# The next batch's first scores issued inside the last feed-forward products

**Profile.** How to read it: one execution, slowest core, us unless ns; L and a number is a source line. 1 busy time by engine, 2 the same in 40 slices (tenths; PEclk the granted TensorE clock), 3 DMA queues, 4 the chain that set the end, 5 groups by cost and what they waited for, 6 DMA issues and landing times.

```text
span 1402.2 us, 23484 instructions
## 1 busy us (share of the span) xinstructions
PE 1209.3 (86%) x6684; PEld 443.9 (32%) x6684; DVE 1107.2 (79%) x2054; ACT 921.9 (66%) x1527; POOL 422.6 (30%) x399
## 2 busy tenths in 40 slices
PE   5635769999999899999999899998999899869958
PEld 2201311344224432344224431344224431233224
DVE  7297869887898869887898869887898879983246
ACT  5553769664985669664985669664985679645713
POOL 4289374510253114510253114510353101100210
PEclk9857879999999999999999999999999999889979
DMA  8710231102112221102112221102112210001000
GB/s 296 217 60 8 54 83 52 28 20 69 54 47 46 47 78 47 29 18 69 54 46 46 47 78 46 39 17 68 46 47 45 47 61 1 1 1 61 1 0 30
DMA packets 35475, 73.73 MB, mean 53 GB/s; under 512 B 7952, under 2 KB 7952, under 8 KB 34832
## 3 DMA queue, kind: packets, MB, share of 16 engines
q1 hardware_dynamic: 35344, 72.13, 17.9%
HBM read 38.39 MB, written 8.39 MB: 33 GB/s over the span
## 4 chain that ended last, share of the span: by engine, by line
PE 52%; DVE 26%; ACT 9%; issue 9%; POOL 1%; SPq 1%; DMA 1%; DVEq 1%; ACTq 0%; POOLq 0%
PE b_ps L1251 11%; DVE stat L920 7%; DVE nmax L915 5%; PE o_ps L1449 5%; PE o_ps L1251 5%; ACT region L750 5%; PE z_ps L1251 4%; PE o_ps L1291 4%; PE b_ps L1278 4%; PE a_ps L1272 4%; ACT etile L733 3%; PE b_ps L1428 2%; PE z_ps L1449 2%; PE b_ps L1439 2%; PE z_ps L1302 2%
## 5 line engine op out<-in xcount | busy, mean ns | idle before, releaser
L733 ACT ACTIVATE etile<-a_ps,nmax 128x512 f32<-128x512 f32 x512 | 369.6, 733 | 143.1 <-DVE nmax L915 143.0
L915 DVE TENSOR_REDUCE nmax<-a_ps 128x1 f32<-128x512 f32 x512 | 346.3, 678 | 59.6 <-PE a_ps L1272 55.8
L750 ACT ACTIVATE region<-b_ps,inv2t 128x512 f32<-128x512 f32 x512 | 353.3, 758 | 57.8 <-PE b_ps L1278 29.0
L920 DVE BATCH_NORM_STATS2 stat<-etile 128x6 f32<-128x512 f32 x512 | 348.2, 682 | 6.8 <-ACT etile L733 6.8
L1272 PE MATMUL a_ps<-kst,qst 96*128 96x512 f16 x512 | 204.3, 403 | 61.4 <-ACT etile L733 46.5
L1278 PE MATMUL b_ps<-qst,kst 97*128 97x512 f16 x512 | 196.0, 393 | 23.6 <-ACT region L750 16.5
L1291 PE MATMUL o_ps<-region,vbuf 128*32 128x512 f32 x1024 | 140.2, 620 | 8.2 <-ACT region L750 6.3
L1278 PEld LDWEIGHTS b_ps<-qst,kst 97*128 97x128 f16 x512 | 49.3, 97 | 302.2 <-ACT region L750 279.9
L1302 PE MATMUL z_ps<-region,ones 128*32 128x512 f32 x1024 | 137.1, 608 | 8.4 <-DVE region L939 8.4
L653 POOL TENSOR_TENSOR region<-region 128x512 f16<-128x512 f32 x64 | 76.6, 1197 | 219.3 <-ACT region L783 219.1
L609 POOL TENSOR_TENSOR region<-region 128x512 f32<-128x512 f32 x32 | 40.9, 1277 | 312.8 <-DVE region L946 312.8
(11 more groups left out here) (278 smaller groups left out, 1961.4 us busy)
## 6 DMA issues: line engine op xcount, KB each, us to landing
kst<-region SPq DMA_DIRECT2D x96, 128.0 KB, 2.3
qst<-region SPq DMA_DIRECT2D x96, 128.0 KB, 2.3
xres<-in_x_dram SPq DMA_DIRECT2D x8, 1024.0 KB, 6.5
out_dram<-xres SPq DMA_DIRECT2D x32, 256.0 KB, 2.1
cin<-in_ctxT_dram SPq DMA_DIRECT2D x30, 256.0 KB, 2.7
cin<-in_x_dram SPq DMA_DIRECT2D x28, 256.0 KB, 2.7
kst<-in_f1T_dram SPq DMA_DIRECT2D x2, 1024.0 KB, 12.7
qst<-in_f2T_dram SPq DMA_DIRECT2D x2, 1024.0 KB, 10.7
```

The lines of the kernel that those rows point to most:

```text
L733: nc.scalar.activation(etile[:, k % E_SLOTS, :], a_ps[k % A_BANKS][:, :], ACT.Exp, bias=nmax[:, slot_of(n), t:t + 1], scale=1.0).then_inc( ...
L750: nc.scalar.activation(probs[:, s % 2, g, :], b_ps[g % 2][:, :], ACT.Exp, scale=inv2t[:, slot:slot + 1]).then_inc(b_exp, 1)
L915: vec.tensor_reduce(nmax[:, slot_of(k // T), k % T:k % T + 1], a_ps[k % A_BANKS][:, :], AX.X, ALU.max, negate=True).then_inc(a_max, 1)
L920: vec.bn_stats(stat[:, slot_of(k // T) * T + k % T, :], etile[:, k % E_SLOTS, :]).then_inc(a_stat, 1)
```

**Starting point.**

| | before |
|---|---|
| time, median of 3 (lowest to highest) | 1405.53 us (1403.91 to 1407.44) |
| profiled execution: its own time / its span | 1404.38 us / 1402.2 us |
| TensorE busy in the span | 1209.3 us (86%) |
| VectorE busy | 1107.2 us (79%) |
| ScalarE busy | 921.9 us (66%) |
| GpSimd busy | 422.6 us (30%) |
| mean granted TensorE clock | 0.939 |
| chain that ended last | PE 52%, DVE 26%, ACT 9%, issue 9% |

**Reference program.**

```python
x = x + tanh(g_xattn) * attention(layernorm(x), ctx, ctx)
x = x + tanh(g_ffn) * ffn(layernorm(x))

# attention, for each batch and head (512 x 512 scores)
qk = Q @ K.T; scores = qk / sqrt(dk)
feats = [mean(scores), mean of row maxima, mean variance of softmax(scores) rows]
log_t = clip(w3 . gelu(w2 . gelu(w1 . feats)))        # one temperature a head
out = softmax(qk / (2 * exp(log_t))) @ V;  out = out @ Wo.T

# ffn
h = gelu(quant(x) @ ternary(w1).T)                     # 512 x 2048
y = quant(h) @ ternary(w2).T
```

**Modification.**

- TensorE: batch i's second scores of set 0 (four `b` tiles) and batch i + 1's first four `a` tiles leave the head of the next turn. They are issued in three parts: two of each after `turn(3)` and ahead of `down(2)`, one of each ahead of `down(3)`, one of each half-way through `down(3)`. The first part waits until the two `b_ps` banks are free, which means that both halves of `turn(3)` have been copied out.
- VectorE: the divisor is made behind the copy of `turn(3)`, with the maxima of `a` tiles 0 and 1, all ahead of the result of `down(2)`; maxima 2 and 3 come ahead of the result of `down(3)`.
- The two halves of `probs` change places, so that set 0 is written where the rounded hidden row lay and not where `down(3)` still reads its left operand.
- ScalarE's order of work stays the same.

```diff
--- before.py
+++ after.py
@@ -56,6 +56,7 @@
 X_STATS_AT = (8, 13)
 NORM_AT = ((0, 3), (1, 0), (1, 2))
 A_BANKS, E_SLOTS, E_LATE, S_LATE = 4, 3, 1, 2
+EARLY = A_BANKS
 assert all(sets + sum(dense) == H * T for sets, dense in (A_PLAN_0, A_PLAN, A_PLAN_7))
 
 LINKS_NORM, LINKS_W, LINKS_M, LINKS_F = 3 * C, 6, 11, 5 * T
@@ -747,7 +748,7 @@
                     act_waits.wait_ge(inv2t_done, nth(b, 1, 1))
                 if g == 0:
                     act_waits.wait_ge(set_used, nth(b, SETS, s - 1))
-                nc.scalar.activation(probs[:, s % 2, g, :], b_ps[g % 2][:, :], ACT.Exp,
+                nc.scalar.activation(probs[:, (s + 1) % 2, g, :], b_ps[g % 2][:, :], ACT.Exp,
                                      scale=inv2t[:, slot:slot + 1]).then_inc(b_exp, 1)
 
             def body(i, par):
@@ -919,9 +920,10 @@
                 dve_waits.wait_ge(a_exp, nth(b, H * T, k + 1))
                 vec.bn_stats(stat[:, slot_of(k // T) * T + k % T, :], etile[:, k % E_SLOTS, :]).then_inc(a_stat, 1)
 
-            def tile_a(b, k):
-
-                row_max(b, k)
+            def tile_a(b, k, looked=False):
+
+                if not looked:
+                    row_max(b, k)
                 if k >= S_LATE:
                     row_stat(b, k - S_LATE)
 
@@ -1042,6 +1044,14 @@
                                   ALU.add, ALU.min).then_inc(mm_free[bank_n], 1)
                 dve_waits.wait_ge(mm_free[bank_n], before + 1)
                 vec.tensor_scalar(logt[:, :], logt[:, :], LOG_T_MIN, None, ALU.max).then_inc(logt_done, 1)
+
+            def divisor(i):
+                dve_waits.wait_ge(expt_done, nth(i, 1, 1))
+                vec.tensor_scalar(inv2t[:, :], expt[:, :], 0.5 / QSCALE, None, ALU.mult).then_inc(inv2t_done, 1)
+
+            def early_max(i, tiles):
+                for k in tiles if stages(i)[0] else ():
+                    row_max(i, k)
 
             def turned_xq(i):
                 for t in range(0, T, 2):
@@ -1145,7 +1155,7 @@
                 for s in range(SETS):
                     for g in range(G4):
                         if has_a and g in set_tiles(i, s):
-                            tile_a(i, set_tiles(i, s)[g])
+                            tile_a(i, set_tiles(i, s)[g], has_b and set_tiles(i, s)[g] < EARLY)
                         if has_b and (s % T, g) in NORM_AT and s >= T:
                             normalise(i - 1, s // T - 1, NORM_AT.index((s % T, g)))
                     if has_p and has_b and s in X_STATS_AT:
@@ -1207,16 +1217,20 @@
                             scale_h(i, t + 1)
                             quantise_h(i, t + 1)
                         turned_h(i, t, has_p)
+                        if t == T - 1 and has_a:
+                            divisor(i)
+                            early_max(i + 1, (0, 1))
                         if t > 0:
                             result(i, t - 1)
                     if has_a and t == 2:
                         temperature(i)
+                if has_a and not has_b:
+                    divisor(i)
+                    early_max(i + 1, (0, 1))
+                if has_a:
+                    early_max(i + 1, (2, 3))
                 if has_b:
                     result(i, T - 1)
-                if has_a:
-                    dve_waits.wait_ge(expt_done, nth(i, 1, 1))
-                    vec.tensor_scalar(inv2t[:, :], expt[:, :], 0.5 / QSCALE, None, ALU.mult) \
-                        .then_inc(inv2t_done, 1)
 
             iterations(dve, dve_waits, body)
 
@@ -1289,7 +1303,7 @@
                 for g in range(G4):
                     n = G4 * G + g
                     ins = mat(o_ps[g * DK:(g + 1) * DK, :], vbuf[par][:, k, n * DK:(n + 1) * DK],
-                              probs[:, s % 2, g, :], start=k == 0, stop=k == T - 1)
+                              probs[:, (s + 1) % 2, g, :], start=k == 0, stop=k == T - 1)
                 if k == T - 1:
                     ins.then_inc(o_full, 1)
 
@@ -1299,24 +1313,21 @@
                 if k == 0 and G > 0:
                     pe_waits.wait_ge(z_out, nth(b, C, G))
                 for g in range(G4):
-                    ins = mat(z_ps[g * DK:(g + 1) * DK, :], ones32[:, 0:DK], probs[:, s % 2, g, :],
+                    ins = mat(z_ps[g * DK:(g + 1) * DK, :], ones32[:, 0:DK], probs[:, (s + 1) % 2, g, :],
                               start=k == 0, stop=k == T - 1)
                 ins.then_inc(set_used, 1)
 
             def body(i, par):
                 has_a, has_b, has_p = stages(i)
                 first, second = (isinstance(i, int) and i == n for n in (-1, 0))
-                if has_a:
+                if has_a and not has_b:
                     pe_waits.wait_ge(qst_in, (i + 1) * (16 * 3 * G4))
                     pe_waits.wait_ge(kst_in, (i + 1) * (16 * 3 * G4))
-                if has_b:
-                    pe_waits.wait_ge(mrow_in, i * 16)
-                    rested(i, has_p, b_ps)
                 for s in range(SETS):
                     for g in range(G4):
-                        if has_b:
+                        if has_b and s > 0:
                             score_b(i - 1, 1 - par, s, g)
-                        if has_a and g in set_tiles(i, s) and not (second and set_tiles(i, s)[g] < A_HEAD):
+                        if has_a and g in set_tiles(i, s) and not (second and set_tiles(i, s)[g] < A_HEAD) and not (has_b and set_tiles(i, s)[g] < EARLY):
                             score_a(i, par, set_tiles(i, s)[g])
                         if has_b:
                             if s > 0 and g == 1:
@@ -1440,12 +1451,26 @@
                                                       ident16[:, :])
                         ins.then_inc(mm_full[bank_n], 1)
 
+                def early(part):
+                    if part == 0:
+                        pe_waits.wait_ge(mrow_in, (i + 1) * 16)
+                        rested(i + 1, stages(i + 1)[2], b_ps)
+                        if stages(i + 1)[0]:
+                            pe_waits.wait_ge(qst_in, (i + 2) * (16 * 3 * G4))
+                            pe_waits.wait_ge(kst_in, (i + 2) * (16 * 3 * G4))
+                    for g in ((0, 1), (2,), (3,))[part]:
+                        score_b(i, par, 0, g)
+                        if stages(i + 1)[0]:
+                            score_a(i + 1, 1 - par, g)
+
                 def down(t):
                     drained(i, f"turn{t}", 0)
                     drained(i, f"turn{t}", 1)
                     bank_n = take(i, f"down{t}")
                     pe_waits.stand()
                     for k in range(KC):
+                        if t == T - 1 and k == KC // 2 and has_a:
+                            early(2)
                         ins = mat(mm_ps[bank_n][:, :], hT[t % 2][:, k, :], f2[:, k, :], start=k == 0, stop=k == KC - 1)
                     ins.then_inc(mm_full[bank_n], 1)
 
@@ -1459,6 +1484,8 @@
                 for t in range(T):
                     if has_b:
                         turn(t)
+                        if t == T - 1 and has_a:
+                            early(0)
                         if t > 0:
                             down(t - 1)
                         if t + 2 < T:
@@ -1488,8 +1515,14 @@
                         bank_n = take(i, "M", 3)
                         mat(mm_ps[bank_n][:, 0:H], w3s[:, :], hid2[:, :], start=True, stop=True) \
                             .then_inc(mm_full[bank_n], 1)
+                if has_a and not has_b:
+                    early(0)
+                if has_a:
+                    early(1)
                 if has_b:
                     down(T - 1)
+                elif has_a:
+                    early(2)
 
             iterations(pe, pe_waits, body)
```

**Outcome.** The kernel needs nearly the same time, 0.49% less.

The changed kernel took 1399.09 us (median of 6 runs, 1396.11 to 1401.26) against 1406.26 us for the kernel before (6 runs, 1403.44 to 1407.44). The ratio is 0.9951, 95% interval 0.9936 to 0.9966: 6.9 us less. The profiled execution took 1399.59 us, its span 1397.5 us (before 1402.2 us), at a mean granted clock of 0.945 (before 0.939).

The account below looks back on a forecast made before the run. The prediction took ScalarE, waiting for the divisor at the turn between batches, as the bound. A likeliest gain of 0.9 us per turn, over seven turns with products and one without, gave about 6.5 us: 1399 us, range 1391 to 1406.

Parts of the forecast that it names:

- ScalarE waits 5.75 us for the divisor and is what the kernel waits for: At the turn between batches, ScalarE sets the pace, standing 5.75 us after expt until VectorE makes the divisor.
- a hole for the drain of turn 3: Before the early scores TensorE must see turn 3 drained, so it idles about 0.9 us.
- 0.4 to 2 us a turn from earlier work, likeliest 0.9, 6.5 us in all: At each turn between batches, earlier exponentials save 0.4 to 2 us, likeliest 0.9; about 6.5 us over all turns.
- The floor of 0.4 us: In the second set, ScalarE keeps at least 0.4 us although the first value products wait for the last result.
- four maxima ahead shorten later waits for maxima: VectorE enters the sets with four maxima, 2.7 us, already made, which can shorten ScalarE's 5.6 us of waits for maxima.
- The way to slower that was named: TensorE paces the first sets, paying the 0.9 us hole whole, values stalling: 1412.5 us; slower by over 0.3%: chance 0.08.
- overlap term: At the turns between batches, work that starts earlier saves about 6.5 us in all.

**Why the total was right and its parts were not.**

**The main cause.** The change took 6.9 us off (ratio 0.9951, 0.9936 to 0.9966). The larger part of it, 4.6 us by the run that shows it best, is not work that starts earlier but TensorE's clock. Call head the time from expt, ScalarE's last step ahead of the divisor, to the third set's first exponential; there are eight, numbered 0 to 7, and head 0, behind the start-up, is left out here. Before, TensorE waited for exponentials between its first scores there, 0.88 to 1.64 us from one start to the next at the longest, and in four of the seven heads (1, 2, 5 and 7) its granted clock then stood at 0.50 for 3.4 us. With six unread products a turn put into those waits of the kernel before, and nothing else, the stretches were gone and the kernel took 1400.48 us, ratio 0.9967 (0.9954 to 0.998): 4.6 us of gain, with the first exponentials waiting 5.75 us for the divisor as before. The four heads became 0.68 to 1.59 us shorter, the other three moved by 0.07 us at most. In the changed kernel none of the seven heads has such a stretch. The executions without a profile agree by their mean granted clock: 0.934 to 0.941 before, 0.947 to 0.950 with the products, 0.944 to 0.949 in the changed kernel. The divisor alone, made behind the copy of turn 3, gave the whole of the measured gain, 0.9954 (0.9941 to 0.9968), and its profile has no such stretch either; TensorE's wait there was 0.50 us where it was 1.07. With the six products on top it stayed at 0.9956. That the shorter waits are how the divisor keeps the clock up is argued from this and was not isolated. The early scores and maxima add nothing that six runs can tell.

**Step: ScalarE waits 5.75 us for the divisor and is what the kernel waits for.** Half right. Moving the divisor alone brought 6.5 us. But ScalarE waited for two things: the first exponential could start only 5.17 us behind expt even with the divisor ready, as its score came no earlier, so the divisor's own worth was 0.58 us, and head 3, with no stretch on either side, became shorter by just that (12.64 to 12.06 us). And with the six products the kernel gained 4.6 us while ScalarE's wait stayed as it was.

**Step: a hole for the drain of turn 3.** Right in kind, too small: 0.9 us forecast, 1.20 us measured. The sum behind it was short too: 0.9 us and eight scores of 0.22 us make 2.7 us, where 2.5 us were added to the end of the last products (665.6 to 668.1), and the timeline puts that end at 662.19 + 3.62 = 665.81. So the second set started 8.21 us behind expt and not 7.55.

**Step: 0.4 to 2 us a turn from earlier work, likeliest 0.9, 6.5 us in all.** This is the step that failed. In heads with no half-speed stretch on either side the change gave 0.19 us (head 3), took 0.70 us (head 4, behind the loop's jump) and gave 0.79 us (head 6). Against the kernel with the six products, which has no stretches either, heads 1, 3 and 5 were 0.26 us shorter and all eight heads together 2.9 us, 1.6 us of them in head 0, where both run at half speed in part. The floor of 0.4 us was wrong because the first value products wait for the last result: forecast at 8.45 us behind expt, they stood at 8.72, and before at 8.77. With the first part moved out of the way of the drain, heads 1, 3 and 5 fell from 12.45 to 11.08 us, which shows that TensorE's hole and not ScalarE held them.

**Step: four maxima ahead shorten later waits for maxima.** Wrong: 5.6 us before, 5.9 us after in the same 72 us. Their worth is another one: with the second scores early but first scores and maxima late, the kernel took 1409.17 us, ratio 1.0023, since the first exponential of the new batch then waits 2.50 us for its maximum.

**The way to slower that was named** (TensorE sets the pace, the hole is paid whole, the values wait for the late result; eight times 0.9 us, which on 1405.53 is 1412.7 and not 1412.5) was right in its parts: taking the hole away gave 1.37 us in heads 1, 3 and 5, and the value products do wait for the last result. It did not make the kernel slower, because TensorE had stood in these heads before the change too, waiting for exponentials (1.07 us at one time): head 3 is 0.19 us shorter even with the hole. What did cost time is something that was not named. In head 4, behind the loop's jump, the changed kernel is 0.70 us slower than the kernel before; TensorE stands there 1.11 us with nothing to wait for that the profile shows. With the first part moved into down 2 such stalls are 1.70 and 1.80 us, and heads 2 and 4 are 15.43 and 16.54 us against 13.50 and 13.29 us with the divisor alone.

**What the prediction did not have** is the clock: it knew it as a mean (0.939) and had no term for it. That its 6.5 us met the measured 6.9 us is chance: a mis-sized overlap term stood in for a clock term that was missing.

**What stays open.** The heads with a half-speed stretch are counted in one profiled execution of each kernel; for the others only the mean granted clock is known, which holds all half-speed time and not the heads' alone. How the 6.9 us divide between clock and earlier work in the changed kernel is therefore an estimate from single heads, and the 4.6 us have an interval from 2.8 to 6.5 us. A higher granted clock is not a faster kernel by itself: with the second scores early alone it was 0.941 to 0.949 at 1409.17 us, with the first part in down 2 it was 0.940 to 0.945 at 1397.81 us. The stalls behind the jump were not isolated by a run of their own. The trace's DMA records hold eight packets of the two instruction queues between 501.8 and 516.4 us, around head 2 of the changed kernel, and two in the same stretch of head 3; the kernel before has nine around its own head 2, so they did not come with the change. By the Trainium skill, "Runtime: NRT & Kernel Launch", "Instruction fetch mechanics", a taken branch to code outside the pages at hand waits until it has been fetched; these packets agree with it, but no run here took the jump away.

**What to carry to other kernels.**

Ask for the granted clock of just the stretch that a change touches: where TensorE works in bursts with waits between them (here 0.88 to 1.64 us from one start to the next), filling or shortening the waits can be worth more than anything that starts earlier, and a few unread products are a cheap test of it. Try the smallest part of a change alone before the whole: here one moved VectorE instruction gave all that the rearranged scores gave. Work that is moved ahead of a place has to be moved with all that it feeds in the same engine's order, and clear of drains and of a loop's jump.

**What the runs showed of the hardware.**

- Six products of 0.22 us a turn that nobody reads made the kernel 4.6 us faster, since 3.4 us at half clock cost 0.7 to 1.6 us in each of four heads.
- Whether a head had its half-speed stretch differed from turn to turn with the same instructions: heads 1 and 5 had it in the kernel before and head 3 did not, with the same 1.45 us between two starts in all three. One long distance does not decide it either: heads 2 and 4 of the changed kernel have 1.46 and 1.70 us and no such stretch.
- Behind the loop's jump TensorE stood 1.8 us between the seventh and the eighth of eight value products that had nothing left to wait for in the profile (with the first part of the early scores in down 2; 1.11 us in the changed kernel).
